# TensorE's tile loop in pairs throughout, with a ninth set of exponents per group

### Which function is being tuned?

```python
proj = einsum('bsd,ed->bse', x, in_proj_w)          # gate, hs, B, C, dt
hBC = silu(conv1d(hBC) + conv_b)                    # 4 taps
dt = clip(softplus(dt + dt_bias), 0, 100)
A_dt = (dt * A).reshape(b, nc, 128, H)
L = exp(segsum(A_dt))                               # exponents: differences of running sums
Y_diag = einsum('bzlhn,bzshn,bhzls,bzshp->bzlhp', Cc, Bc, L, xch)
Y_off = einsum('bzlhn,bzhpn,bhzl->bzlhp', Cc, prev, exp(A_cum))
y = (Y_diag + Y_off) + hs * D
g = y * silu(gate)
out = rms_norm_per_group(g) * norm_w
x = x + out @ out_proj_w.T
```

### Which lines change?

TensorE's program alone goes over the tiles by a new function. In groups 0 to 6 the pair loop makes four passes, and nothing is written out between it and the window. The eighth tile of a group is then the same code as the second, fourth and sixth, so it makes exponents too, from the rows of the next group's first tile, which are in the buffer of that parity; nobody reads them, and the window makes the same exponents again. TensorE's `diff_ready` count rises by two more per group, which the fourth argument of its `Tally` puts into every wait on it. The last group and the other engines' programs are as before. The wait of ScalarE's step on the exponents and that of SyncE are the same in place, with the new counts.

```diff
+def over_pairs(eng, step, window):
+    with eng.Fori(0, G - 1) as g:
+        with eng.Fori(0, TPG // 2) as p:
+            step(g, 2 * p, 0, True, True, True)
+            step(g, 2 * p + 1, 1, True, True, True)
+        window(g, True)
+    with eng.Fori(0, TPG // 2 - 1) as p:
+        step(G - 1, 2 * p, 0, True, True, True)
+        step(G - 1, 2 * p + 1, 1, True, True, True)
+    step(G - 1, TPG - 2, 0, True, False, True)
+    step(G - 1, TPG - 1, 1, False, False, False)
+    window(G - 1, False)
...
-        dready = Tally(sem("diff_ready"), 0, OWN)
+        dready = Tally(sem("diff_ready"), 0, OWN, OWN)
...
-            over_tiles(pe, step, window)
+            over_pairs(pe, step, window)
```

### What did one profiled run look like?

The page is one execution under the profiler, slowest core; times in us unless marked ns, Lnnn a source line. Parts: engine busy times, 40 slices in busy tenths (PEclk is TensorE's granted clock), DMA queues, the critical chain, the costliest instruction groups (busy, mean ns, idle before and its releaser), DMA issues.

```text
span 1745.3 us, 34624 instructions
## 1 busy us (share of the span) xinstructions
PE 1712.1 (98%) x10520; PEld 1403.5 (80%) x10520; DVE 1263.2 (72%) x1894; ACT 846.3 (48%) x1275; POOL 1194.7 (68%) x868
## 2 busy tenths in 40 slices
PE   6999999999999999999999999999999999899998
PEld 5788888888888888888888888888888787688887
DVE  6888648863887288728883788468845887877777
ACT  4666346643664366435653665356634663222221
POOL 3599559964897489757985799569955988423330
PEclk9999999999999999999999999999999999999999
DMA  3333012211231123102220222023201211111101
GB/s 102 99 90 85 23 50 91 86 30 43 79 92 43 31 80 92 55 19 85 80 73 19 73 80 85 19 61 85 86 12 56 92 56 64 49 37 49 48 13 48
DMA packets 71341, 107.23 MB, mean 61 GB/s; under 512 B 16740, under 2 KB 25060, under 8 KB 71304
## 3 DMA queue, kind: packets, MB, share of 16 engines
q1 hardware_dynamic: 70296, 105.38, 20.4%
q10 hardware_dynamic: 1008, 1.38, 0.3%
HBM read 103.51 MB, written 3.15 MB: 61 GB/s over the span
## 4 chain that ended last, share of the span: by engine, by line
PE 84%; DVE 9%; issue 4%; ACT 1%; DVEq 1%; DMA 0%; POOL 0%; ACTq 0%
PE proj L839 15%; PE proj L841 14%; PE proj L840 14%; PE y L999 8%; PE y L969 6%; PE y L971 6%; PE y L970 6%; DVE v L1168 3%; PE y L983 3%; PE y L839 1%; PE y L841 1%; PE y L840 1%; DVE hs L1182 1%; PE decay L943 1%; PE decay L839 1%
## 5 line engine op out<-in xcount | busy, mean ns | idle before, releaser
L839 PE MATMUL proj<-xhi,w_hi 128*128 128x512 f32 x1072 | 432.8, 404 | 3.8 <-DVE gate L1187 3.6
L841 PE MATMUL proj<-xhi,w_lo 128*128 128x512 f32 x1072 | 419.5, 391 | 0.0
L840 PE MATMUL proj<-xlo,w_hi 128*128 128x512 f32 x1072 | 419.5, 391 | 0.0
L1168 DVE SCALAR_TENSOR_TENSOR v<-proj,par_sb,v 128x510 f32<-128x510 f32 x378 | 275.2, 742 | 20.8 <-DVE v L1168 9.7
L477 POOL TENSOR_TENSOR g_lo<-gated,g_hi 128x512 fp32r<-128x512 f32 x127 | 163.0, 1286 | 183.6 <-ACT g_hi L716 183.5
L839 PEld LDWEIGHTS proj<-xhi,w_hi 128*128 128x128 f32 x1072 | 201.8, 188 | 63.4 <-issue 14.4
L495 POOL TENSOR_TENSOR gated<-hs,gate 128x512 f32 (+1 forms) x126 | 188.5, 1517 | 71.9 <-DVE hs L1299 71.9
L841 PEld LDWEIGHTS proj<-xhi,w_lo 128*128 128x128 f32 x1072 | 201.8, 188 | 43.2
L840 PEld LDWEIGHTS proj<-xlo,w_hi 128*128 128x128 f32 x1072 | 202.2, 189 | 37.8
L438 POOL TENSOR_TENSOR w_lo<-w_raw,w_hi 128x512 fp32r<-128x512 f32 x144 | 182.0, 1283 | 55.0 <-ACT w_hi L593 55.0
L612 ACT ACTIVATE v<-proj,par_sb 128x512 f32<-128x512 f32 x126 | 98.1, 779 | 238.9 <-PE proj L841 238.9
(11 more groups left out here) (198 smaller groups left out, 3336.8 us busy)
## 6 DMA issues: line engine op xcount, KB each, us to landing
w_raw<-in_win SPq DMA_DIRECT2D x144, 256.0 KB, 2.7
fade_l<-faded SPq DMA_DIRECT2D x128, 256.0 KB, 3.3
wo_raw<-in_wout SPq DMA_DIRECT2D x64, 256.0 KB, 2.7
M<-in_w SPq DMA_DIRECT2D x14, 512.0 KB, 3.8
row_r<-rows SPq DMA_DIRECT2D x256, 3.0 KB
row_l<-rows SPq DMA_DIRECT2D x256, 3.0 KB
cb<-in_w SPq DMA_DIRECT2D x7, 512.0 KB, 3.2
out<-resid SPq DMA_DIRECT2D x8, 256.0 KB, 2.0
```

The source lines that it names most:

```text
L839: e.matmul(o, hi_l, hi_r, start=first, stop=False)
L840: e.matmul(o, hi_l, lo_r, start=False, stop=False)
L841: return e.matmul(o, lo_l, hi_r, start=False, stop=last)
L1168: e.scalar_tensor_tensor(dst[:, :, d:S], src[:, :, 0:S - d], weights(K - 1 - d), dst[:, :, d:S], ALU.mult, ALU.add)\
```

### How long did it take before?

| | |
|---|---|
| time, median of 3 runs | 1747.42 us (1747.06 to 1761.38) |
| profiled execution, its own time | 1747.38 us |
| its span | 1745.3 us |
| mean granted TensorE clock | 0.996 |
| PE matmul busy | 1712.1 us (98%) |
| DVE busy | 1263.2 us (72%) |
| POOL busy | 1194.7 us (68%) |
| ACT busy | 846.3 us (48%) |
| chain that ended last | PE 84%, DVE 9%, issue 4% |

### What did the forecast say?

TensorE was taken to bound the group loop; 1747.4 us plus 0.6 to 2.3 us for the ninth exponents, less perhaps a little for the shorter program, gave 1748.2 us, range 1744 to 1753 us.

### Did it help?

New time over old: 0.9958, so close to no change.

| | median us | lowest | highest | executions |
|---|---|---|---|---|
| before | 1754.63 | 1746.75 | 1778.92 | 20 |
| changed | 1747.28 | 1746.27 | 1748.38 | 20 |

The ratio is 0.9958 with a 95% interval of 0.9939 to 0.9977: the changed kernel is faster by 0.2 to 0.6%. The lowest time didn't move (1746.75 and 1746.27 us). What went away is the scatter, and it had steps. Of the 20 executions before, 6 lie at 1746.8 to 1747.6 us, 8 at 1753.6 to 1755.6, 4 at 1761.0 to 1761.9, one at 1768.55 and one at 1778.92: steps of about 7 us, on which only the highest doesn't lie. All 20 of the changed kernel lie within 2.1 us. The three times known at first (1747.06, 1747.42 and 1761.38 us) held two of the lowest step and one of the third.

What follows compares the result with a forecast made beforehand.

Steps and rivals of the forecast that it cites:

- TensorE binds the loop: In the group loop, TensorE was taken as the bound: busy 180.16 of 180.69 us in one group, at full granted clock.
- The ninth set of exponents: Four 15-row matmuls between the eighth tile's y and its last two projections: 0.33 us each set, 0.6 to 2.3 us in all.
- VectorE's gate: In the eighth tile TensorE idles 0.24 us until this frees the bank; that idle time was to hide most of 0.33 us.
- The ninth set could wait for the rows of the next group's first tile: Rows landing late stall each group 2.5 us before the last projections: 1765 us; slower by over 1% had chance 0.05.
- A jump back costs nothing that the trace shows: One more pair-loop jump in each of seven groups; stretches with one last 15.11 and 15.12 us, without one 15.11 us.
- a shorter program has at most 3.7 us to give back: TensorE's idle time in the group loop, 0.53 us per group over seven groups, was all a shorter program could recover.
- The sum starts at 1747.4 us: The time of the kernel before, 1747.4 us, to which the forecast added 0.6 to 2.3 us.

### Why was the prediction wrong?

The main cause of the gain: before, the loop over groups in TensorE's program was about 1,550 instructions long and lay so that it reached into an eighth block of 256. In part of the executions a jump back to its start found the code gone, and each such miss cost about 7 us (inferred for the kernel before, as said at the end of this part, and traced in a kernel with a loop ten instructions longer). The changed loop, with two copies of a tile and not four, has 1,104 instructions and touches five or six blocks wherever it lies, and none of its jumps misses: 20 executions lie within 2.1 us, where the kernel before scattered over 32 us. Two runs show it beside the change itself: with 16 idle increments put ahead of the unchanged loop, which only moves its code, the kernel took 1746.94 us (ten executions within 1.2 us, no steps), against 1747.28 us for the changed kernel; and with four copies and the ninth exponents, a loop ten instructions longer than before, it took 1789.15 us, 7.0 us for each of six jumps, where the same kernel moved by 100 instructions took 1752.19 us, about 5 of which the increments cost.

The steps of the prediction, one by one:

- *TensorE binds the loop, busy for 180.16 of 180.69 us in a group.* True of the trace. In the kernel at 1789 us it was busy for 184.47 of 188.80 us, with part of that at half the clock.
- *The ninth set of exponents takes 0.33 us and mostly fills a wait for VectorE's gate, so it costs 0.6 to 2.3 us in all.* The set took 0.33 us, and TensorE's waits for the gate fell from 3.6 to 2.4 us. The six executions of the kernel before on its lowest step have a median of 1747.02 us, so the changed kernel's 1747.28 us leave 0.3 us for seven sets. The mechanism was right and the cost came out below its lower bound, by less than single executions differ (2.1 us).
- *The ninth set could wait for the rows of the next group's first tile, 2.5 us a group, which would be slower by over 1%.* It didn't, and no run shows that price: no wait stands ahead of it in the changed kernel's chain.
- *A jump back costs nothing that the trace shows, and a shorter program has at most 3.7 us to give back.* This step failed. The jumps it looked at were those inside a pair loop of some 464 instructions: 15.11 and 15.12 us for a tile with one, against 15.11 us without. The jump that cost was the one over the whole group, and it cost nothing in that trace because the execution traced had no miss. In the kernel whose jumps all missed, TensorE stood 3.4 us at each on average (3.90 us at the first) while its code was fetched, then ran at a granted clock of 0.50 for 5 to 6 us; in place of nothing, a miss cost 7.0 us.
- *The sum starts at 1747.4 us.* This failed with it. 1747.42 us was the median of three executions, one of which lay at 1761.38 us; the median of 20 was 1754.63. The predicted end, 1748.2 us, is within 1 us of what was measured, because the sum started by chance from an execution without a miss, which is where the change leads. The kernel before was 7 us slower than that number, so almost no change was forecast where 0.4% were gained. An execution 14 us above two that agree within 0.4 us was two steps of 7 us and a sign that something came and went; the trace, of the lowest step, couldn't show it.

The Trainium skill, in Runtime: NRT & Kernel Launch, section Instruction fetch mechanics, says that TensorE's instruction memory holds 128 KiB and is refilled in blocks of 16 KiB (256 instructions). The packets of 16 KB agree. By the same section of the Trainium skill, a taken branch whose target isn't in the current window of two pages must wait for a fetch of its page. The standstill of 3.90 us at the jump agrees that there is a wait, but the window of two pages doesn't hold for TensorE here: a loop of about 97 KB (1,550 instructions) jumped back six times with no fetch at all. The same section of the Trainium skill calls the memory only two cache lines, and for TensorE the measurement decides against that too.

The 128 KiB of the Trainium skill are eight blocks. A loop that touches eight would fit in them by itself, yet the two that touched eight are the ones with misses (one of them inferred), and those that touched seven ran without a miss. A reading that fits is that one more block is fetched ahead: the kernel at 1789 us made nine fetches in each group, for eight blocks touched, and one of them went out ahead of the jump. Which block a packet brings stands in no trace, so this reading isn't shown.

What stays open: why the kernel before missed only in part of its jumps. Its loop ends some six instructions behind the last border, and the run with ten more missed every time, which fits a race between the fetch that the border sets off and the jump that follows it. The one trace of the kernel before, without a miss, has no such fetch, and the trace at 1789 us has one 2 us ahead of the one at the jump; but no execution of the kernel before with a miss in it was traced. That its steps are such misses rests on their size (about 7 us, the measured price of one) and on their going away when the code was moved or cut. The borders themselves are inferred too, from where TensorE stood still behind the jump at 1789 us, eight instructions into the loop, and from which placements missed.

### What carries over to other kernels?

Count the instructions of TensorE's outermost loop in the built program, all copies of the body and what is written out in it. In this kernel, at a little over six blocks of 256, the loop's place decided whether its jumps missed, and an edit ahead of it could move it there or away; a body of fewer copies (4.3 blocks) was safe in both places tried. The other lengths run were 1,518 and 1,560 instructions. When single executions of one kernel lie in even steps, look for an event that happens a whole number of times, and distrust a trace of the lowest step: run a variant in which it happens always.

### What did the runs show of the hardware that was not expected?

- With four copies and the ninth exponents, nine fetches of 16 KB were made in every group (73 packets in the span against 19), and all six jumps missed: that loop never settled. The kernel before mostly lost one or two steps of 7 us, so there a miss wasn't followed by one in every later pass.
- At such a jump a standstill of 3.90 us was followed by some 5 us at a granted clock of 0.50, which raised the price of a miss from about 4 to 7.0 us.
- A group's variance took 1.68 us as 16 matmuls of full width (128 by 128 weights, one column) and 1.03 us as 32 of half width: 105 against 32 ns each. Half the instructions were the slower way.
